# The combine stage of a graph network rewritten without loops: buffers for eight tiles of expert rows, root on VectorE, projections copied by ScalarE, seven shares

## The diff under test

Only `combine` changes, and a helper `inverse_root` is added. All loops are written out, so every wait is against a constant, and the stage has semaphores of its own (`PhaseSems`), which are cleared at its end with a barrier. The load of `acc` is cut into the seven shares of `SHARES`, of 6, 9, 10, 10, 8, 4 and 2 tiles, and stands behind the weight transfers on SP's queue. `expert_rows` gets eight buffers; GpSimd takes its indices straight from `slots` and waits for `y_used` only from the ninth tile on. VectorE takes a tile's statistics (`row_stats`) right after its add, and between the two it stages one tile of the share before, if one is left; what is left of that share at the end of its own is staged in one go. Then `share_stats` makes mean and inverse root for the share: the root by a first guess from the number's bits and three rounds of a Newton step. VectorE waits for its own results with `drain` in place of a semaphore. Both copies of the product go to ScalarE, into four buffers (`kept`) and `node_terms`. TensorE and SP keep their order, tile by tile.

```diff
-            for d, k in node_tiles(g):
-                g.wait_ge(y_used.h, d + 1)
-                g.tensor_copy(idx[:, k, 0:2], slots[:, :, bass.ds(d, 1)].rearrange("p a d -> p (a d)")).then_inc(slot_idx.h, 1)
-                g.wait_ge(slot_idx.h, d + 1)
-                g.tensor_tensor(carrier[:], psrc[:, 0:1], psrc[:, 0:1], ALU.add)
+            for d in range(NT):
+                if d >= YRING:
+                    g.wait_ge(y_used.h, d - YRING + 1)
                 for j in range(2):
-                    g.indirect_dma_start(expert_rows[:, k, j, :], None, slot_out,
-                                         bass.IndirectOffsetOnAxis(ap=idx[:, k, j:j + 1], axis=0)).then_inc(y_in[k].h, 16)
+                    g.indirect_dma_start(expert_rows[:, d % YRING, j, :], None, slot_out,
+                                         bass.IndirectOffsetOnAxis(ap=slots[:, j, d:d + 1], axis=0)).then_inc(y_in[d % YRING].h, 16)
...
+            behind = []
+            for c, (lo, hi) in enumerate(SHARES):
+                v.wait_ge(x_in[c].h, 16)
+                for d in range(lo, hi):
+                    add_experts(d)
+                    if behind:
+                        stage_row(behind.pop(0))
+                    row_stats(d)
+                while behind:
+                    stage_row(behind.pop(0))
+                share_stats(lo, hi)
+                behind = list(range(lo, hi))
+            while behind:
+                stage_row(behind.pop(0))
...
+    def inverse_root(v, r, q, u):
+        half_bits = u.bitcast(I32)
+        v.tensor_scalar(half_bits, q.bitcast(I32), 1, None, ALU.arith_shift_right)
+        v.drain()
+        v.tensor_scalar(r.bitcast(I32), half_bits, -1.0, float(ROOT_BITS), ALU.mult, ALU.add)
+        for _ in range(3):
+            v.drain()
+            v.tensor_tensor(u, r, r, ALU.mult)
+            v.drain()
+            v.scalar_tensor_tensor(u, u, -0.5, q, ALU.mult, ALU.mult)
+            v.drain()
+            v.scalar_tensor_tensor(r, u, 1.5, r, ALU.add, ALU.mult)
...
+            def keep(d):
+                a.wait_ge(multiplied.h, d + 1)
+                if d >= KEPT:
+                    a.wait_ge(ft_out[d % KEPT].h, 16 * (d // KEPT))
+                a.activation(kept[:, d % KEPT, :], ps[2 + d % 2][:, 0:HCOLS], ACT.Copy)
+                a.activation(node_terms[:, d, :], ps[2 + d % 2][:, HCOLS:WCOLS], ACT.Copy).then_inc(ft_ready.h, 1)
```

More of the change, by code:

```diff
@@ L1921, in _ @@
+                            v.drain()
+                            op = v.tensor_reduce(dst, prod[:].rearrange("p (h d) -> p h d", d=HD), AX.X, ALU.add)
+                            v.drain()
                     v.nop().then_inc(wcat_ready.h, 1)
[L1922 to L1943, removed]
@@ L1961, in _, with add_experts @@
-                    two_ahead(v, stage_rows, keep, close_part)
+                    def add_experts(d):
+                        k, row = d % YRING, acc[:, d, :]
+                        v.wait_ge(y_in[k].h, 32 * (d // YRING + 1))
+                        v.scalar_tensor_tensor(row, expert_rows[:, k, 0, :], gate[:, 0, d:d + 1], row, ALU.mult, ALU.add)
+                        v.drain()
+                        v.scalar_tensor_tensor(row, expert_rows[:, k, 1, :], gate[:, 1, d:d + 1], row, ALU.mult, ALU.add).then_inc(y_used.h, 1)
@@ new lines, in keep @@
+                    def keep(d):
[4 more added lines that the diff above has]
+                        a.activation(node_terms[:, d, :], ps[2 + d % 2][:, HCOLS:WCOLS], ACT.Copy).then_inc(ft_ready.h, 1)
+                    for d in range(NT):
+                        turned_to_lhs(d)
+                        if d >= 1:
+                            keep(d - 1)
@@ L1967, in _, with turn_row @@
+                    keep(NT - 1)
                 @block.tensor
                 def _(pe):
-                    pe.wait_ge(wcat_ready.h, 1)
-                    turn_and_multiply(pe, wcat, rows_ready, WCOLS)
-            x_loaded.base += 16
-            project_counted()
-            stored.base -= 16 * NT
+                    def turn_row(d):
+                        pe.wait_ge(rows_ready.h, d + 1)
+                        if d >= 2:
+                            pe.wait_ge(lhs_set.h, d - 1)
+                        for c in range(FC):
+                            mm = pe.transpose(ps[d % 2][:, c * P:(c + 1) * P], stage[:, d % 2, c * P:(c + 1) * P], ident[:])
+                        mm.then_inc(turned2.h, 1)
@@ new lines, in project @@
+                    def project(d):
+                        pe.wait_ge(lhs_set.h, d + 1)
+                        if d >= 2:
+                            pe.wait_ge(ft_ready.h, d - 1)
+                        for c in range(FC):
+                            mm = pe.matmul(ps[2 + d % 2][:, 0:WCOLS], lhs[:, d % 2, c, :], wcat[:, c, 0:WCOLS], start=(c == 0), stop=(c == FC - 1))
+                        mm.then_inc(multiplied.h, 1)
+                    pe.wait_ge(wcat_ready.h, 1)
+                    for d in range(NT):
+                        turn_row(d)
+                        if d >= 1:
+                            project(d - 1)
```

88 lines of the change are left out of this document (54 added, 34 removed).

## The program it belongs to

```python
out = (weights[:, :, None] * sel).sum(axis=1)      # each node's two experts
x = x + out
z = _layernorm(x, axis=-1)
ft = (z @ W_fc).reshape(N, H, D)                   # 8 heads of 32
eh = einsum('nhd,hd->nh', ft, attn_h)              # a number per node and head
et = einsum('nhd,hd->nh', ft, attn_t)
```

## Where the time went without the edit

| what | us |
|---|---|
| median of three runs | 7308.65 (7301.93 to 7327.49) |
| the profiled execution | 7256.06 |
| its span | 7253.6 |
| the stage `combine` in it, to the next stage's first VectorE instruction | 5099.9 to 5350.6 |
| TensorE busy in 251.2 us of it | 96.1 |
| VectorE busy | 121.5 |
| GpSimd busy | 114.4 |
| ScalarE busy | 21.0 |

### One profiled run, no edit

How to read it: one execution, slowest core, us unless ns; L and a number is a source line. 1 busy time by engine, 2 the same in 40 slices (tenths; PEclk the granted TensorE clock), 3 DMA queues, 4 the chain that set the end, 5 groups by cost and what they waited for, 6 DMA issues and landing times. The chain is left out here.

```text
span 7253.6 us, 103085 instructions
## 1 busy us (share of the span) xinstructions
PE 4740.8 (65%) x24677; PEld 3378.1 (47%) x24678; DVE 3016.9 (42%) x7211; ACT 2585.7 (36%) x6664; POOL 3434.1 (47%) x3696
## 2 busy tenths in 40 slices
PE   3167777765666665666666529999326666667499
PEld 2045555443333332333333519999214444545466
DVE  7333333333333333333333402222436666767821
ACT  5334443333333333333333314454014334433121
POOL 0266666656666665666666350000445556654000
PEclk6566666665666666666666559999667777777599
DMA  2466666655555555555555331111433333332100
GB/s 76 137 163 165 166 165 166 164 161 141 147 146 146 145 148 141 154 153 156 155 155 155 86 143 36 35 36 35 127 108 83 91 90 94 92 90 73 49 16 20
DMA packets 512969, 835.31 MB, mean 115 GB/s; under 512 B 207309, under 2 KB 357446, under 8 KB 512678
## 3 DMA queue, kind: packets, MB, share of 16 engines
q0 software_dynamic: 209424, 640.25, 32.9%
q1 hardware_dynamic: 303382, 193.44, 8.8%
HBM read 722.42 MB, written 110.95 MB: 115 GB/s over the span
## 5 line engine op out<-in xcount | busy, mean ns | idle before, releaser
L953 POOL DMA_INDIRECT rows<-node_limbs,psrc x2496 | 2361.0, 946 | 1462.8 <-issue 571.8
L1217 PE MATMUL ps<-rows,hot 128*128 128x257 bf16 x7488 | 1636.1, 387 | 1124.9 <-issue 682.0
L1012 DVE TENSOR_TENSOR shared<-shared,ps 128x257 f32 x2496 | 1055.8, 423 | 2185.9 <-remote 1125.2
L1217 PEld LDWEIGHTS ps<-rows,hot 128*128 128x128 bf16 x7488 | 865.2, 130 | 1817.3 <-issue 1049.9
L2074 POOL DMA_INDIRECT rows<-attn_table,psrc x832 | 787.1, 946 | 571.7 <-PE ps L2379 240.5
L2379 PE MATMUL ps<-rows,hot 128*128 128x264 f32 x1664 | 642.2, 543 | 273.9 <-issue 110.8
L1130 ACT ACTIVATE away<-iota_f,pdl 128x128 f32<-128x128 f32 x2496 | 761.0, 386 | 108.6 <-PE ps L1217 66.7
L2379 PEld LDWEIGHTS ps<-rows,hot 128*128 128x128 f32 x1664 | 407.5, 262 | 422.0 <-issue 206.3
L2196 DVE TENSOR_TENSOR sums<-sums,ps 128x264 f32 x832 | 356.8, 429 | 239.2 <-remote 113.9
L1901 POOL COPY idx<-slots 128x2 int32 (+1 forms) x49 | 9.4, 192 | 862.2 <-DVEq L1911 798.4
L1815 PEld LDWEIGHTS ps<-feat 128*128 128x128 f32 x3392 | 396.7, 193 | 6.3 <-DVE feat L1746 0.9
(11 more groups left out here) (432 smaller groups left out, 5988.9 us busy)
## 6 DMA issues: line engine op xcount, KB each, us to landing
rows<-node_limbs,psrc POOLq DMA_INDIRECT x2496
feat<-in_edge_attr_dram SPq DMA_DIRECT2D x832, 32.0 KB
node_limbs<-limbs SPq DMA_DIRECT2D x99, 196.0 KB, 3.7
slot_rows<-zeros SPq DMA_DIRECT2D x108, 128.0 KB
feat<-slot_rows SPq DMA_DIRECT2D x106, 128.0 KB
slot_out<-feat SPq DMA_DIRECT2D x106, 128.0 KB, 1.9
rows<-attn_table,psrc POOLq DMA_INDIRECT x832
node_limbs<-limbs SPq DMA_DIRECT2D x12, 784.0 KB, 3.6
```

The source lines that it names most:

```text
L953: g.indirect_dma_start(rows[:, n % RING, :], None, tables[k % 2], bass.IndirectOffsetOnAxis(ap=psrc[:, n:n + 1], axis=0)).then_inc(row_sem ...
L1012: v.tensor_tensor(row, row, ps[banks(k, i)[h * G + b]][:, 0:F + 1], ALU.add).then_inc(added.h, 1)
L1217: mm = pe.matmul(ps[cycle[s]][:, 0:F + 1], hot[:, 2 * half + h, b, :], rows[:, s, m * LIMB:m * LIMB + F + 1], start=(m == 0), stop=(m == 2))
```

## Timing with the edit

New time over old: 0.9896, so faster.

The changed kernel takes 7233.9 us (median of four runs, 7232.65 to 7243.11), the kernel before 7308.9 beside it: a ratio of 0.9896, 95% interval 0.9876 to 0.9916, **75 us less**. 7211 was predicted, range 7190 to 7252.

A forecast was written before the change was run, and what follows sets the result against it. The stage was taken as a chain, not a load: gathers at 124.9 us would set the pace over VectorE's 119. With the tail, the next stage starts at 5253.0 against 5350.6: 7308.65 - 97.6 = 7211 us, range 7190 to 7252.

The forecast's parts named there:

- The start: Stage start: attention weights go first on SP's queue, reach VectorE at 5107 (5126.5 before), first add at 5111 (5131.04 before).
- The pace of the gathers: GpSimd's 98 gathers: 1.274 us each, 2.55 a tile (3.21 before), 124.9 us in all, with hardly a wait on VectorE.
- VectorE beside it: VectorE during the gathers: 49 tiles at 1.77 us, seven closings at 4.0 and 4 more, 119 us in all.
- The gathers set the pace: Middle of the stage: gathers' 124.9 us exceed VectorE's 119, so gathers pace the stage until shares shrink at the end.
- The rule: Skill's statement that VectorE and GpSimd share locked memory ports, so VectorE can delay GpSimd's transfers; trace showed 1.29 against 1.274 us.
- ScalarE's copies: Sign of a wrong forecast: ScalarE's copies wait for the table's stores, which have four buffers, 10 us, for a landing.
- The end: Tail: last tiles, closings, TensorE's rows and ScalarE's copies, then 2.4 and 0.5 us; next stage starts 5247.7 to 5258.4.
- Rival 1: Stage start: weights come no earlier, GpSimd stands about 12 us with full buffers; 85 us less, 7223; chance 0.13.
- Rival 2: Gathers stay at 3.21 us a tile because transfers crowd each other, 157 us; 65 us less, 7243; chance 0.12.
- Rival 3: Only one pair of gathers makes headway at a time, 5.0 us each, 245 us; 15.6 us longer, 7324; chance 0.03.
- Rival 4: GpSimd stands while VectorE works on a tile, 1.37 us more, 3.92 a tile; 37 us less, 7272; chance 0.03.
- Rival 5: VectorE is late all along and the ring stays empty, or the next stage gives the gain back; about 7300; chance 0.03.

The follow-up runs named there:

- run 4: Changed kernel with the residual's loads put back ahead of the attention weights on SP's queue; stage 200.2 us, 0.9922 of the kernel before.
- run 6: Changed kernel with one gather a tile in place of two, the second expert's row left out; stage 137.2 us, whole 7194.2 us, one run.
- run 1: Changed kernel with eight buffers for the projected rows in place of four; stage 181.9 us, 0.9912 of the kernel before.
- run 2: Changed kernel with the shares' seven stores issued on ScalarE's queue in place of SP's; stage 184.9 us, 0.9902 of the kernel before.
- run 9: Changed kernel with two node tiles of expert rows in flight in place of eight; stage 197.8 us, 0.9911 of the kernel before.
- run 11: Changed kernel with GpSimd waiting before each pair for the previous tile's first gather to land; stage 219.1 us, 0.9937 of the kernel before.
- run 5: Changed kernel with each indirect gather replaced by a plain transfer of the same bytes; stage 138.1 us, whole 7197.2 us, one run.

## Afterwards

### Why the prediction was right, and where it was not

**The start: right.** VectorE had the weights 9.0 us after the stage's start (7 forecast) and added from 13.5 (11 forecast), before the eight buffers were full. Run 4 shows that the reordering carries its share.

**The pace of the gathers: right as a duration.** 1.258 us from start to start against 1.274. But GpSimd lost 16.7 us waiting for VectorE, which was to be "hardly".

**VectorE beside it: the step that failed.** Its work was sized well: 1.79 us a tile against 1.77, a closing in 3.7 to 4.1 against 4.0, where nothing disturbs them. The sum of 119 us left out what it loses while the gathers run without a stop: 24.4 us of pauses, all but one of 3.5 us waits for its own results, and 16.1 of late signals. "The gathers set the pace" was therefore wrong; VectorE's chain did. Two terms carry the miss of 30 us (183.4 from SP's first instruction, 153.1 forecast): the last gather was over at 143.4 us instead of 125.2, 18 late, of which 16.7 are GpSimd's waits for VectorE; and behind it came 40.0 us instead of 27.9, as VectorE then still had seven tiles to add (forecast two or three).

**The rule: weighed on one side only.** The trace of before was asked whether the gathers get slower beside VectorE, and they do not (1.29, 1.274 and now 1.258). I did not ask what they do to the others, and the sum gave that no bound. The Trainium skill, SBUF — State Buffer, section "Who interferes with whom", does state that a VectorE instruction with two inputs in SBUF contends with a GpSimd instruction that reads SBUF, and that "PE and ACT never wait on anyone". As an account of this loss the trace does not bear it out: the adds, which have two such inputs, take 0.47 to 0.53 us beside the pauses and 0.47 to 0.49 in run 6 without them, pauses also stand ahead of the statistics, which have one, and it is ScalarE that came 7.4 us behind TensorE.

**ScalarE's copies: the right row, the wrong reason.** The prediction named it as a sign of being wrong "if ScalarE's copies wait for the stores of the table". The sign appeared, 24.3 us, but runs 1 and 2 show that no store is behind it. "Remote" says only that the sender is not on record.

**The end: right.** From the closing of the share of eight (5308.6) to the next stage it is 33.8 us, at the short end of the forecast (5214.1 to 5247.7, or 5215.6 to 5258.4: 33.6 to 42.8), with 3.0 behind the last copy (2.4 and 0.5 forecast).

**The rivals.** Rival 1 (weights no earlier) did not happen; with the old order, in run 4, the stage was 17.6 us longer against some 12. Rivals 2 and 3 rested on a pair of gathers that took 5.0 us where 2.0 are normal; gathers did not slow. Whether what stands in that row was already a late signal is not known. Rival 4 named the right two engines and the wrong one of them as the victim. Rival 5 had VectorE late all along, as it was through the middle of the stage, but gave up the whole gain for it.

**The range: partly luck.** The forecast's own ends were 7206 to 7217, and 7233.9 lies outside them. It lies inside 7190 to 7252 because the range made room for rivals 1 and 2 (7223 and 7243), and neither happened; delays that the prediction did not have came to a like amount. By the stage alone (67.8 us less) the time would be 7241, inside as well.

**What stays open.** Shown is that the pauses and late waits come where GpSimd, after 20 us and more of indirect gathers one behind the other, goes on with few stops, and that they are not there with half of them, with plain transfers that leave it idle time, and with a wait in each pair. What in a run of gathers holds the others up, and whether results or only the signals for them are late (matmul ends are modelled), is not shown; nor whether the recording has a part in it, since every run was profiled. That rival is a serious one, as the traces lose records in the same stretches: of the 16 signals that each gather raises as its rows land, the changed kernel's trace holds 260 of 1568 in this stage, that of the kernel before 1070, run 9's 869, run 6's 541 of 784, run 11's 1417 and run 5's, with plain transfers, all 1568.

### What to carry to other kernels

When a change lets an engine run without its old waits, price both directions: what the others do to it, and what it does to them, over a stretch as long as the one to come: up to eight gathers in a row cost nothing here, a series of over twenty did. A rate read where the other engines rest (here the routing stage) says nothing on the second. And when a wait names no sender, test the cause that it suggests, by more buffers or another queue, before building on it.

### What was not expected of the hardware

With more than some twenty gathers issued one every 1.258 us, VectorE's waits for its own results went from 0.1 to 2.0 us, and ScalarE's start behind TensorE to as much as 7.4; in the run with 24 gathers more, single waits reached 13.6 us. At one gather in 1.79 us there was no such wait in the whole stage.
